# Who adds the two gathered result rows at the end of a routed decoder layer: VectorE alone, or GpSimd and VectorE in turn

## The chip, the cores and the metric

The kernel runs on one core of a Trainium2 chip. The number that counts is the device time of one execution in microseconds (us). The kernel before took 874.52 us as the median of 3 runs (872.37 to 874.79). One further execution was taken by the hardware profiler; it took 872.26 us, of which the trace shows a span of 870.5 us from the first instruction to the last. Engines are called PE (TensorE), DVE (VectorE), ACT (ScalarE), POOL (GpSimd) and SP (SyncE); SPq and POOLq are their issuing of DMAs and bookkeeping.

## The reference

4096 tokens (64 sequences of 64) of 128 numbers pass through a transformer layer with self-attention, cross-attention and a feed-forward block, and then through a mixture of experts. What matters here is the last step:

```python
def _L0_ffn_ref(x, Wg_s, Wu_s, Wd_s, Wg, Wu, Wd, Wr, rb):
    def _expert(x, Wg, Wu, Wd):
        return jax.nn.silu(x @ Wg.T) * (x @ Wu.T) @ Wd.T
    shared = _expert(x, Wg_s, Wu_s, Wd_s)
    logits = jnp.einsum('bsh,eh->bse', x, Wr) + rb
    probs = jax.nn.sigmoid(logits)
    scores, idx = jax.lax.top_k(probs, TOP_K)          # TOP_K = 2, 8 experts
    cw = (jax.nn.one_hot(idx, E_ROUTED, dtype=x.dtype) * scores[..., None]).sum(-2)
    out = shared
    for e in range(E_ROUTED):
        out = out + cw[..., e:e + 1] * _expert(x, Wg[e], Wu[e], Wd[e])
    return out
...
x = x + jnp.tanh(g_xattn[0]) * _L0_xattn_ref(_layernorm(x, axis=-1), ...)
x = x + jnp.tanh(g_ffn[0]) * _L0_ffn_ref(_layernorm(x, axis=-1), ...)
```

Each token thus gets three things added at the end: the residual with the shared expert (the kernel holds it in `x_gated`), and one weighted row from each of its two chosen experts. All of it is float32.

## The kernel before, in words

The program is written engine by engine. Each engine runs its instructions strictly in the order written, and they meet only by semaphores. There is no scheduler.

Most of the span is a software pipeline over 64 attention slots. It leaves every token's normed row twice in a DRAM table `rows`, sorted by expert. Then 39 blocks of 256 sorted rows each are taken through their expert. For each block, SP loads the rows, PE turns and multiplies them, ACT and DVE do the activation and product, and ACT weights the result. POOL then writes the 256 result rows to the DRAM tensor `y_rows` with two indirect DMAs (`scatter`, L1167). A token's first result row lies in the first half of `y_rows`, its second in the second half.

The tail follows once all scatters have landed. The 4096 tokens are cut into NG = 8 groups of 4 tiles, so a group is 128 partitions x 512 float32 numbers, or 256 KB.

- SP first waits for the scatters (L285), then issues 16 loads (L288): for each group in turn, the first rows into `x_all` and the second rows into `c_all`. `y_in` in the code is this pair of tiles. `y_loaded[g]` counts both loads of group g.
- DVE runs `combine(g)` for g = 0 to 7. It waits for `y_loaded[g]`, adds `c_all` onto `x_all` (L945, the "half sum"), waits for that, and adds the half sum onto `x_gated` (L948, the "final sum", which counts `summed`).
- SP, behind its 16 loads, waits for `summed` group by group and issues one store of 256 KB for each (L291). After the last it waits for all stores, and the program ends.
- POOL has nothing to do after its last scatter; PE and ACT are done before it.

All 24 transfers of the tail, loads and stores, are issued by SP on one hardware queue (q1), in that order.

Of the kernel before, what the change touches and what calls it, by code (L numbers as in the profile page):

```python
# [5 lines left out]
ALU = mybir.AluOpType  # L6
# [11 lines left out]
NG = TOK // GT  # L18
# [44 lines left out]
def network(nc, net, a, out):  # L63
# [11 lines left out]
    with ExitStack() as ctx:  # L75
        sb = lambda name, shape, dt=F32: ctx.enter_context(nc.sbuf_tensor(f"a_{name}", shape, dt))
        fb = lambda name, shape, dt=F32: ctx.enter_context(nc.sbuf_tensor(f"f_{name}", shape, dt))
        sem = lambda name: ctx.enter_context(nc.semaphore(name))
# [42 lines left out]
        y_in = (x_all, c_all)  # L121
# [40 lines left out]
        unit_full, silu_done, silu_half, hid_done, down_full, down_out = (  # L162
            sem(n) for n in ("unit_full", "silu_done", "silu_half", "hid_done", "down_full", "down_out"))
        scattered = [sem(f"scattered{n}") for n in range(YS)]
        y_loaded, half_sum, summed, stored = [sem(f"y_loaded{n}") for n in range(NG)], sem("half_sum"), sem("summed"), sem("stored")

        layer = lambda n: ORDER[n][0]
        tile = lambda n: ORDER[n][1]
# [17 lines left out]
        def first_layer_at(n):  # L186

            return tile(n) if slot(n) and layer(n) == "sa" else None
# [12 lines left out]
        tiles = lambda g: slice(TG * g, TG * g + TG)  # L201
# [530 lines left out]
        def _(dve):  # L732
# [208 lines left out]
                                               scalar=net.ffn_gate[:, 0:1], in1=r[:, tiles(g)], op0=ALU.mult, op1=ALU.add).then_inc(down_out, 1)  # L941

            def combine(g):
                dve.wait_ge(y_loaded[g], 32)
                nc.vector.tensor_tensor(y_in[0][:, tiles(g)], y_in[0][:, tiles(g)], y_in[1][:, tiles(g)], ALU.add).then_inc(half_sum, 1)  # L945
                dve.wait_ge(down_out, shared_down(g) + 1)
                dve.wait_ge(half_sum, g + 1)
                nc.vector.tensor_tensor(r[:, tiles(g)], r[:, tiles(g)], y_in[0][:, tiles(g)], ALU.add).then_inc(summed, 1)  # L948

            for t in STEPS:  # L950
# [7 lines left out]
                n = first_layer_at(t + 5)  # L958
                if n is not None:
                    input_stats(n)  # L960
                n = first_layer_at(t + 4)
# [58 lines left out]
            for g in range(NG):  # L1020
                combine(g)

        @block.gpsimd
        def _(pool):
# [139 lines left out]
            def scatter(b):  # L1164
                pool.wait_ge(down_out, block_down(b) + 1)
                for s in range(2):
                    nc.gpsimd.indirect_dma_start(out=yd, out_offset=bass.IndirectOffsetOnAxis(ap=xs[:, b % XS, s, P:P + 1].bitcast(U32), axis=0),  # L1167
                                                 in_=ys[:, b % YS, s, :], in_offset=None).then_inc(scattered[b % YS], 16)

            for t in STEPS:  # L1170
                n = first_layer_at(t + 5)
# [36 lines left out]
                    send(SEND_STEP[t])  # L1208
            for b in range(NB):
                scatter(b)  # L1210

def program(nc, a, out):
# [74 lines left out]
```

## Time and profile before

| | |
|---|---|
| median of 3 runs (lowest to highest) | 874.52 us (872.37 to 874.79) |
| profiled execution, its own time | 872.26 us |
| its span from first to last instruction | 870.5 us |
| time around the span | 1.76 us |
| busy share of PE, DVE, ACT, POOL | 89%, 72%, 69%, 62% |
| mean granted TensorE clock | 0.968 of full speed |
| DMA, mean over the span | 59.05 MB, 68 GB/s |
| last scatter issued by POOL | 847.46 us |
| first load of the tail issued by SP | 849.83 us |
| last final sum on DVE begins | 865.20 us |

Busy shares are averages over the whole span, and the tail, the last 21 us, looks nothing like them: there PE, ACT and POOL do nothing, while the DMA engines are busy almost throughout. The last slices of the profile's row of engines say it in short: PE 0, DVE 4, POOL 0 in the last fortieth of the span, and 292 GB/s moved.

### The profile page before, as it was taken

What the parts mean: (1) busy time and instruction counts of PE and PEld (TensorE: products, weight loads), DVE (VectorE), ACT (ScalarE), POOL (GpSimd) and SP (SyncE); (2) the same over time, 40 slices, a digit from 0 to 9 for tenths busy, and PEclk for the clock granted to TensorE, in tenths of its full rate; (3) what the DMA queues carried; (4) which work ended last, traced back from release to release, by engine and by line L of the source; (5) the groups of instructions that cost most, each with busy time, mean ns of one, the idle gap of its engine ahead of it and who ended that gap; (6) DMA issues with size and microseconds to landing.
All of it is one profiled execution on the core that took longest, in us unless ns stands there. A gap on an engine that the chain in (4) does not pass through costs nothing.

```text
span 870.5 us, 37255 instructions
## 1 busy us (share of the span) xinstructions
PE 776.4 (89%) x15938; PEld 680.1 (78%) x15938; DVE 626.7 (72%) x1478; ACT 601.9 (69%) x1000; POOL 540.7 (62%) x958
## 2 busy tenths in 40 slices
PE   4889999999999999999999999999985776999950
PEld 3778888888888888899889898898874544899950
DVE  3767778788888977988897887778776555344424
ACT  3667777888888788878888887887884331466630
POOL 2446466666655687678758766766676463377770
PEclk9999999999999999999999999999999798899995
DMA  7594486611100000000000000000000011334328
GB/s 204 215 290 103 102 205 155 164 50 34 31 25 18 13 18 12 7 13 25 6 9 19 18 7 12 18 13 7 12 19 16 19 50 32 86 106 111 108 68 292
DMA packets 75924, 59.05 MB, mean 68 GB/s; under 512 B 6161, under 2 KB 68497, under 8 KB 75505
## 3 DMA queue, kind: packets, MB, share of 16 engines
q1 hardware_dynamic: 71216, 47.21, 19.9%
q0 software_dynamic: 4544, 9.45, 3.2%
q8 instruction: 129, 2.11, 1.0%
q14 instruction: 35, 0.28, 0.1%
HBM read 24.62 MB, written 29.92 MB: 63 GB/s over the span
## 4 chain that ended last, share of the span: by engine, by line
PE 62%; DVE 14%; ACT 13%; issue 5%; POOL 3%; DMA 2%; SPq 0%; POOLq 0%; DVEq 0%
PE ps L33 11%; PE ps L34 10%; PE ps L35 10%; PE ps L405 6%; PE ps L382 5%; PE ps L393 5%; PE ps L416 4%; POOL y_rows L1167 3%; PE ps L420 3%; PE ps L521 3%; PE ps L442 3%; DVE a_o_lo L787 2%; ACT f_h L636 2%; ACT L636 2%; ACT a_prob L617 2%
## 5 line engine op out<-in xcount | busy, mean ns | idle before, releaser
L1086 POOL TENSOR_TENSOR a_prob<-a_prob,a_rtotal 128x512 f32<-128x512 f32 x128 | 134.2, 1069 | 86.2 <-DVE a_rtotal L783 85.7
L787 DVE TENSOR_TENSOR a_o_lo<-ps,a_o_hi 128x1024 f16<-128x1024 f32 x64 | 78.1, 1220 | 51.1 <-ACT a_o_hi L626 51.0
L607 ACT ACTIVATE a_qT<-ps 128x1024 f32<-128x1024 f32 x64 | 65.9, 1029 | 61.4 <-PE ps L35 61.2
L617 ACT ACTIVATE a_prob<-a_prob 128x512 f32<-128x512 f32 x128 | 75.7, 623 | 39.8 <-DVE a_prob L773 39.8
L1167 POOL DMA_INDIRECT y_rows<-a_pT,a_early x78 | 74.7, 957 | 42.6 <-issue 22.3
L773 DVE TENSOR_TENSOR a_prob<-ps,a_top 128x512 f32<-128x512 f32 x128 | 82.5, 686 | 2.2
L382 PEld LDWEIGHTS ps<-a_kT,a_qT 64*64 64x64 f32 x4096 | 73.7, 135 | 12.3 <-issue 8.1
L770 DVE TENSOR_REDUCE a_top<-ps 128x16 f32<-128x1024 f32 x64 | 77.7, 1214 | 7.1 <-PE ps L382 7.1
L382 PE MATMUL ps<-a_kT,a_qT 64*64 64x64 f32 x4096 | 74.1, 219 | 7.0 <-issue 7.0
L1161 POOL DMA_INDIRECT rows<-f_pay,f_at_i x64 | 64.9, 1015 | 21.3 <-issue 15.8
L626 ACT ACTIVATE a_o_hi<-ps 128x1024 f16<-128x1024 f32 x64 | 65.7, 1026 | 17.1 <-PE ps L405 16.7
L778 DVE TENSOR_REDUCE a_total<-a_prob 128x16 f32<-128x1024 f32 x64 | 76.9, 1202 | 0.0
L405 PEld LDWEIGHTS ps<-a_pT,a_v 64*64 64x64 f32 x4096 | 65.6, 135 | 11.3 <-issue 4.2
L405 PE MATMUL ps<-a_pT,a_v 64*64 64x64 f32 x4096 | 74.4, 221 | 0.0
L612 ACT ACTIVATE a_kT<-ps 128x1024 f32<-128x1024 f32 x64 | 65.8, 1028 | 5.9 <-PE ps L35 5.9
L602 ACT ACTIVATE a_v<-ps 128x1024 f32<-128x1024 f32 x64 | 66.1, 1033 | 3.7 <-PE ps L35 3.6
L1048 POOL TENSOR_SCALAR a_in_var<-a_in_mv 128x1 f32<-128x1 f32 x32 | 7.1, 223 | 98.3 <-DVE a_in_mv L753 98.3
L393 PE MATMUL ps<-ident,a_prob 128*128 128x128 f32 x512 | 67.2, 275 | 0.0
L621 ACT ACTIVATE a_pT<-ps 128x1024 f32<-128x1024 f32 x64 | 65.2, 1019 | 2.4 <-PE ps L393 2.0
L931 DVE TENSOR_TENSOR a_prob<-a_qT,ps 128x512 f32<-128x512 f32 x51 | 35.1, 688 | 43.8 <-ACT a_qT L660 43.8
L660 ACT ACTIVATE a_qT<-ps 128x512 f32<-128x512 f32 x51 | 30.5, 597 | 44.6 <-PE ps L35 44.6
L393 PEld LDWEIGHTS ps<-ident,a_prob 128*128 128x128 f32 x512 | 58.8, 143 | 0.1
(220 smaller groups left out, 2812.2 us busy)
## 6 DMA issues: line engine op xcount, KB each, us to landing
rows<-a_early SPq DMA_DIRECT2D x16, 1056.0 KB, 10.3
a_early<-rows SPq DMA_DIRECT2D x39, 132.0 KB, 2.9
a_early<-in_late SPq DMA_DIRECT2D x10, 256.0 KB, 6.0
c_all<-in_ctxT SPq DMA_DIRECT2D x1, 2048.0 KB, 12.7
x_gated<-in_x SPq DMA_DIRECT2D x4, 512.0 KB, 7.7
f_pay<-f_pay SPq DMA_DIRECT2D x32, 64.0 KB, 1.8
x_all<-y_rows SPq DMA_DIRECT2D x8, 256.0 KB, 5.4
c_all<-y_rows SPq DMA_DIRECT2D x8, 256.0 KB, 5.9
```

The source lines that it names most:

```text
L33: nc.tensor.matmul(out, w_hi, x_hi, start=start, stop=False, skip_group_check=True)
L34: nc.tensor.matmul(out, w_hi, x_lo, start=False, stop=False, skip_group_check=True)
L35: return nc.tensor.matmul(out, w_lo, x_hi, start=False, stop=stop, skip_group_check=True)
L382: ins = nc.tensor.matmul(out[cols, r, i, b], qT[rows, 2 * i + c, keys], kT[rows, 2 * i + c, keys], start=False, stop=True, skip_group_chec ...
L393: ins = nc.tensor.transpose(out[:, r, i], prob[:, n % 2, r, i].rearrange("p b s -> p (b s)"), ident[:])
L405: ins = nc.tensor.matmul(out[64 * r:64 * r + 64, b, c8], v[rows, n % 3, 2 * c8 + r], pT[rows, r, i, c], start=True, stop=True, skip_group_ ...
L617: nc.scalar.activation(prob[:, n % 2, r], prob[:, n % 2, r], ACT.Exp, scale=SCALE).then_inc(exp_done, 1)
L770: nc.vector.tensor_reduce(top[:].rearrange("p r g -> p (r g)"), src.rearrange("p r g s -> p (r g) s"), AX.X, ALU.max).then_inc(top_done, 1)
L773: nc.vector.tensor_tensor(prob[:, n % 2, r].rearrange("p i b s -> p (i b) s"), src[:, r], top[:, r].unsqueeze(2).to_broadcast([P, 8, S]), ...
L787: nc.vector.tensor_tensor(o_lo[:].rearrange("p c b s -> p b c s"), pair[2].rearrange("p b (c s) -> p b c s", c=8), o_hi[:].rearrange("p c ...
L1086: nc.gpsimd.tensor_tensor(p, p, rtotal[:, r].unsqueeze(2).to_broadcast([P, 8, S]), ALU.mult).then_inc(prob_done, 1)
L1167: nc.gpsimd.indirect_dma_start(out=yd, out_offset=bass.IndirectOffsetOnAxis(ap=xs[:, b % XS, s, P:P + 1].bitcast(U32), axis=0), in_=ys[:, ...
```

## The change

POOL gets a loop behind its last scatter. For each odd group it waits until both result rows are loaded and adds them, and counts a new semaphore `pool_sum`. DVE adds the two rows of the even groups only, and does all 8 final sums; for an odd group it waits for `pool_sum` first. SP's program is unchanged, and so are PE's and ACT's.

```diff
             def combine(g):
-                dve.wait_ge(y_loaded[g], 32)
-                nc.vector.tensor_tensor(y_in[0][:, tiles(g)], y_in[0][:, tiles(g)], y_in[1][:, tiles(g)], ALU.add).then_inc(half_sum, 1)
+                if g % 2 == 0:
+                    dve.wait_ge(y_loaded[g], 32)
+                    nc.vector.tensor_tensor(y_in[0][:, tiles(g)], y_in[0][:, tiles(g)], y_in[1][:, tiles(g)], ALU.add).then_inc(half_sum, 1)
+                    dve.wait_ge(half_sum, g // 2 + 1)
+                else:
+                    dve.wait_ge(pool_sum, g // 2 + 1)
                 dve.wait_ge(down_out, shared_down(g) + 1)
-                dve.wait_ge(half_sum, g + 1)
                 nc.vector.tensor_tensor(r[:, tiles(g)], r[:, tiles(g)], y_in[0][:, tiles(g)], ALU.add).then_inc(summed, 1)
...
             for b in range(NB):
                 scatter(b)
+            for g in range(1, NG, 2):
+                pool.wait_ge(y_loaded[g], 32)
+                nc.gpsimd.tensor_tensor(y_in[0][:, tiles(g)], y_in[0][:, tiles(g)], y_in[1][:, tiles(g)], ALU.add).then_inc(pool_sum, 1)
```

On DVE, these are the instructions of groups 0 to 3 in the tail before; `x_all` and `c_all` hold the two result rows, `x_gated` the output to be.

```order
L945 TENSOR_TENSOR x_all<-x_all,c_all 128x512 [waits y_loaded0]
L948 TENSOR_TENSOR x_gated<-x_gated,x_all 128x512 [waits half_sum,down_out]
L945 TENSOR_TENSOR x_all<-x_all,c_all 128x512 [waits y_loaded1]
L948 TENSOR_TENSOR x_gated<-x_gated,x_all 128x512 [waits half_sum,down_out]
L945 TENSOR_TENSOR x_all<-x_all,c_all 128x512 [waits y_loaded2]
L948 TENSOR_TENSOR x_gated<-x_gated,x_all 128x512 [waits half_sum,down_out]
L945 TENSOR_TENSOR x_all<-x_all,c_all 128x512 [waits y_loaded3]
L948 TENSOR_TENSOR x_gated<-x_gated,x_all 128x512 [waits half_sum,down_out]
```

Now DVE has these for the same four groups.

```order
L946 TENSOR_TENSOR x_all<-x_all,c_all 128x512 [waits y_loaded0]
L951 TENSOR_TENSOR x_gated<-x_gated,x_all 128x512 [waits down_out,half_sum]
L951 TENSOR_TENSOR x_gated<-x_gated,x_all 128x512 [waits down_out,pool_sum]
L946 TENSOR_TENSOR x_all<-x_all,c_all 128x512 [waits y_loaded2]
L951 TENSOR_TENSOR x_gated<-x_gated,x_all 128x512 [waits down_out,half_sum]
L951 TENSOR_TENSOR x_gated<-x_gated,x_all 128x512 [waits down_out,pool_sum]
```

The half sums of the odd groups are gone from DVE, four of 16 instructions in the whole tail. The half sum of an even group now stands behind a final sum that waits for POOL.

On POOL, these were the last instructions before: scatters (L1167) and the end of the program.

```order
L1167 DMA y_rows<-a_pT,a_early 12288x128
L1167 DMA y_rows<-a_pT,a_early 12288x128 [waits down_out]
L1167 DMA y_rows<-a_pT,a_early 12288x128
L1167 DMA y_rows<-a_pT,a_early 12288x128 [waits down_out]
L1167 DMA y_rows<-a_pT,a_early 12288x128
L75 UNCONDITIONAL_BRANCH
```

Now the last scatters (numbered L1170 in the changed file) are followed by four adds.

```order
L1170 DMA y_rows<-a_pT,a_early 12288x128 [waits down_out]
L1170 DMA y_rows<-a_pT,a_early 12288x128
L1216 TENSOR_TENSOR x_all<-x_all,c_all 128x512 [waits y_loaded1]
L1216 TENSOR_TENSOR x_all<-x_all,c_all 128x512 [waits y_loaded3]
L1216 TENSOR_TENSOR x_all<-x_all,c_all 128x512 [waits y_loaded5]
L1216 TENSOR_TENSOR x_all<-x_all,c_all 128x512 [waits y_loaded7]
L75 UNCONDITIONAL_BRANCH
```

Nothing on POOL moved ahead of or past a scatter; the adds only come behind the last one. The last group, 7, is one of POOL's.

## Rows read from the trace of the kernel before

**Rows 1.** Chain that ended last, 849 to 871 us: start, us, what.
```profile
by line: DVE x_gated L948 22.0%; DMA c_all<-y_rows 21.9%; DVE x_all L945 19.9%; DMA y_rows<-a_pT,a_early 10.1%; SPq L288 5.5%; issue 3.4%; DVEq L947 0.7%; SPq L285 0.2%
...
851.17 4.83 DMA c_all<-y_rows
...
856.02 0.70 DVE x_all L945
856.72 0.03 issue
...
856.81 0.69 DVE x_gated L948
857.51 0.61 DVE x_all L945
```

**Rows 2.** Instructions in order of time, tail: start, us, engine, line [idle before].
```profile
847.46 0.96 POOL L1167 DMA_INDIRECT y_rows<-a_pT,a_early  x1 [0.31 <-issue]
849.83 0.34 SPq L288 DMA_DIRECT2D x_all<-y_rows  x1
...
856.02 0.69 DVE L945 TENSOR_TENSOR x_all<-x_all,c_all 128x512 f32<-128x512 f32 x1 [1.02 <-DMA c_all<-y_rows]
...
857.60 0.43 SPq L288 DMA_DIRECT2D c_all<-y_rows  x1
...
864.41 0.68 DVE L945 TENSOR_TENSOR x_all<-x_all,c_all 128x512 f32<-128x512 f32 x1
865.20 0.69 DVE L948 TENSOR_TENSOR x_gated<-x_gated,x_all 128x512 f32<-128x512 f32 x1
```

**Rows 3.** Stretches of 1 us: busy by engine, granted clock, DMA share, GB/s.
```profile
850.00:851.00 1.00, 0.00 (x0) 0.00 (x0) 0.00 (x0) 0.00 (x0) 0.00 (x0) 0.50 0.07 12
851.00:852.00 1.00, 0.00 (x0) 0.00 (x0) 0.00 (x0) 0.00 (x0) 0.00 (x0) 0.50 0.90 281
...
859.00:860.00 1.00, 0.00 (x0) 0.00 (x0) 0.90 (x2) 0.00 (x0) 0.00 (x0) 0.50 1.05 404
...
868.00:869.00 1.00, 0.00 (x0) 0.00 (x0) 0.00 (x0) 0.00 (x0) 0.00 (x0) 0.50 1.14 342
869.00:870.00 1.00, 0.00 (x0) 0.00 (x0) 0.00 (x0) 0.00 (x0) 0.00 (x0) 0.50 0.31 91
```

**Rows 4.** DMA issues by line, first and last load: count, KB, us to landing.
```profile
x_all<-y_rows SPq DMA_DIRECT2D x1, 256.0 KB, 2.8
...
c_all<-y_rows SPq DMA_DIRECT2D x1, 256.0 KB, 6.5
```

**Rows 5.** Line 291, first and last store: issue duration ns, issue start; landing.
```profile
L291 SPq DMA_DIRECT2D out<-x_gated x1: 432/432/432, 858.1 to 858.1; - x1
DMA to landing us min/median/max: 6.7/6.7/6.7
...
L291 SPq DMA_DIRECT2D out<-x_gated x1: 556/556/556, 866.0 to 866.0; - x1
DMA to landing us min/median/max: 4.1/4.1/4.1
```

**Rows 6.** Groups of POOL instructions, forms apart; then line 1086's durations.
```profile
L1055 POOL TENSOR_TENSOR x_all<-x_all,wide_ca_bo 128x128 f32<-128x128 f32 x32 | 14.8, 461 | 0.0
...
L1048 POOL TENSOR_SCALAR a_in_var<-a_in_mv 128x1 f32<-128x1 f32 x32 | 7.1, 223 | 98.3 <-DVE a_in_mv L753 98.3
...
L1086 POOL TENSOR_TENSOR a_prob<-a_prob,a_rtotal x128: 1031/1042/1330, 26.2 to 649.9; 128x512 f32<-128x512 f32 x128
```

**Rows 7.** Line 744's durations; DVE and POOL instructions near 188 and 120 us.
```profile
L744 DVE SCALAR_TENSOR_TENSOR late_lo<-a_early,late_hi x20: 411/582/1267, 119.7 to 310.8; 128x256 f16<-128x256 f32 x20
...
188.43 1.27 DVE L744 SCALAR_TENSOR_TENSOR late_lo<-a_early,late_hi 128x256 f16<-128x256 f32 x1
...
187.28 2.13 POOL L1086 TENSOR_TENSOR a_prob<-a_prob,a_rtotal 128x512 f32<-128x512 f32 x2
...
119.70 0.42 DVE L744 SCALAR_TENSOR_TENSOR late_lo<-a_early,late_hi 128x256 f16<-128x256 f32 x1
...
119.70 1.33 POOL L1086 TENSOR_TENSOR a_prob<-a_prob,a_rtotal 128x512 f32<-128x512 f32 x1 [3.47 <-DVE a_rtotal L783]
```

More of the change, by code:

```diff
@@ L164, in network @@
         scattered = [sem(f"scattered{n}") for n in range(YS)]
-        y_loaded, half_sum, summed, stored = [sem(f"y_loaded{n}") for n in range(NG)], sem("half_sum"), sem("summed"), sem("stored")
+        y_loaded, half_sum, pool_sum, summed, stored = [sem(f"y_loaded{n}") for n in range(NG)], sem("half_sum"), sem("pool_sum"), sem("summed"), sem("stored")
         layer = lambda n: ORDER[n][0]
```

## The prediction, made before the changed kernel ran

> **What bounds the kernel now.** The change touches only the last 21 us, so the question is what sets the end there. I read the chain that ended last first, because it names DVE. In the stretch from 849 to 871 us, final sums (line 948) hold 22.0% of the chain and half sums (line 945) 19.9% [rows 1]. From 856.02 us on it steps from one DVE add to the next, with no wait for data in between. Read alone, this says: DVE is the bound, so take work off it.
>
> The instructions in order of time weaken that. DVE waited 1.02 us for the rows of group 1 (loaded at 851.17 + 4.83 = 856.00 us) and has run since [rows 1, 2]. The last of the 16 loads was issued at 857.60 us and took 6.5 us to land, so group 7 was complete at 864.1 us [rows 2, 4]. DVE began its half sum of group 7 at 864.41 us [rows 2]. So at the end of the loads DVE was only 0.3 us behind the data. Six groups arrived in 864.1 - 856.0 = 8.1 us, 1.35 us each; a group costs DVE 0.70 + 0.70 = 1.40 us (856.81 and 857.51 are the starts of two consecutive adds, and 856.02 and 856.81 of two dependent ones, 0.79) [rows 1]. DVE and the loads keep step almost exactly.
>
> The third view is that of the stretches. From 851 us the DMA engines are taken up: share 0.90 at 851, 1.05 at 859 and 1.14 at 868 us, and 0.31 in the last stretch [rows 3]. They don't pause. The stores tell in which order the bytes go. The first store was issued at 858.1 us and landed 6.7 us later, at 864.8 us; the last was issued at 866.0 us and landed 4.1 us later, at 870.1 us [rows 5]. The first store thus landed 0.7 us behind the last load, although it was issued only 0.5 us after it, and the eight landed at a mean distance of (870.1 - 864.8) / 7 = 0.76 us. 262,144 bytes in 0.76 us are 345 GB/s, which is the 342 GB/s of the stretch at 868 us [rows 3]. This is one queue, served in order: 16 loads, then 8 stores, with no gap. The end is 864.1 + 8 x 0.76 = 870.2 us, by bytes alone. The chain showed DVE because it follows the last semaphore, not because DVE was late.
>
> **How much slack has the last store?** The first load of the tail found an empty queue. It was issued at 849.83 us, bytes flowed from about 851.0 us (12 GB/s before, 281 after), and it landed 2.8 us after its issue [rows 2 to 4]. The last store took 4.1 us, so 4.1 - 2.8 = 1.3 us of that was waiting behind other stores. It can be issued as late as 866.0 + 1.3 = 867.3 us before the end moves. Its final sum began at 865.20 us and took 0.69 us, ending at 865.89 us [rows 2]; the issue followed 0.1 us later. So the final sum of group 7 may end at 867.2 us for nothing.
>
> **The change part by part.** Four half sums leave DVE: 4 x 0.70 = 2.8 us of its work. By itself this moves only the times at which stores are issued, and issued stores wait in the queue.
>
> Four adds of 128x512 appear on POOL. POOL issued its last scatter at 847.46 us and has nothing else, so it waits ready from 848.4 us [rows 2]. The trace shows no add of two full float32 tiles of this size there. The nearest row is line 1086: same size and type, in1 repeated along the row, 1.042 us in the median [rows 6]. Adds of two full tiles of a quarter of the size take 0.461 us, and the smallest operation 0.223 us [rows 6]; 0.223 + 4 x (0.461 - 0.223) = 1.18 us. If nothing of the 0.461 us were a fixed part, it would be 1.84 us. I take 1.04 us, the row of the same size, and keep 1.18 and 1.84 us for the range. None of these is below DVE's 0.69 us.
>
> Two waits are added. DVE's final sum of an odd group waits for POOL, and behind it stand the half sum and the final sum of the next even group, and so the stores of both. Nothing else waits there. Without any interference, with 0.1 us for a handoff (0.79 - 0.69 within DVE [rows 1]):
> - Group 1: loaded 856.0, POOL until 857.1, final sum until 857.85 us, against 857.50 us before. Even group 2, loaded at 857.35 us, starts 0.4 us late.
> - Groups 3 and 5 repeat this with arrivals at 858.7 and 861.4 us. DVE catches up in each pair of groups, as a pair asks 3 x 0.7 = 2.1 us of it and arrives in 2.7 us.
> - Group 7: loaded 864.1, POOL until 865.2, final sum until 865.95 us, against 865.89 us before.
>
> That is the core of it. The last group is POOL's, and it arrives at 864.1 us; behind it come 1.04 + 0.1 + 0.69 us whatever DVE did before. The last store is issued at 866.1 us instead of 866.0, 1.2 us ahead of the 867.3 us that count. The change of time is 0.
>
> **Interference.** Both engines will now add at the same time. What that does, the trace shows elsewhere. DVE's line 744 reads two tiles of SBUF and takes 0.411 us at best and 1.267 us at worst [rows 7]. At 188.43 us it started in the second of two POOL multiplies that lasted until 189.41 us, and ended at 189.70 us: 1.27 us. At 119.70 us both engines started together; there DVE kept its 0.42 us, and POOL took 1.33 us instead of 1.04 us [rows 6, 7]. Whoever is second waits for about all of the first. So in the tail, POOL's add and DVE's would go in turn.
>
> The Trainium skill says this too: by "SBUF — State Buffer" (section "Who interferes with whom") a VectorE instruction with two SBUF inputs and a GpSimd instruction that reads SBUF exclude each other, the later one blocking fully. By that rule, the trace agrees: the 1.27 us at 188.43 us are a full block. By the rule the sum is the one below, 0 to 0.3 us; by the durations alone it was 0.
>
> With turns taken: group 3's add waits for DVE's final sum of group 2 and ends at 860.25 us; group 5's slips between two adds of group 4 and holds the second, which ends at 863.25 us; group 7's starts behind the half sum of group 6 at 864.5 us, ends at 865.5 us, and holds the final sum of group 6, which ends at 866.15 us. The final sum of group 7 ends at 866.8 us, or at 867.05 us if DVE wins the last race. Both are before 867.2 us. The forecast stays at 0, with 0.3 us for what remains of such small delays.
>
> **The rivals.**
> - *The turns make the last store late.* If no add of the two engines from 856.0 us on overlaps another: 4 x 1.04 on POOL, 10 x 0.69 on DVE, 14 gaps of 0.07 us, together 12.1 us, until 868.1 us. The store is issued at 868.2 and lands 2.8 us later, at 871.0 us: +0.9 us. With 1.18 us per POOL add it is 868.7 and 871.6 us: +1.5 us. For it: the rows of line 744. Against: part of POOL's work falls where DVE waits for it anyway, and the arrivals have gaps. (The Trainium skill's page "SBUF — State Buffer", section "Who interferes with whom", speaks for this rival.)
> - *POOL's add is slow and in turns.* With 1.84 us the same sum is 856.0 + 7.4 + 6.9 + 1.0 = 871.3 us, landing at 874.2 us: +4.1 us, slower by 0.5%. It decides from 0.3% = 2.6 us on, which needs about 1.5 us per add. Against: a POOL operation of exactly this size reads 1.042 us.
> - *The chain is right and DVE is the bound.* Then 4 x 0.70 = 2.8 us go, to 871.7 us on the median, just over 0.3%. Against: the data of group 7 come at 864.1 us, and the stores leave the queue at a fixed distance.
> - *The whole run wanders.* Three runs spread over 2.4 us, 0.28%; a median may move by 0.3% with the tail unchanged.
>
> **How the numbers follow.** The sum is made on the profiled execution: a span of 870.5 us plus 1.76 us around it, 872.26 us, which is 2.3 us (0.26%) below the median of 874.52 us, so it is one of the low runs. Its change carried to the median gives 874.52 + 0.1 = 874.6 us. A measurement of this kernel can tell about 0.3%, 2.6 us, from no change. Chances: forecast 0.63, last store late 0.24, slow POOL 0.04, DVE the bound 0.03, wandering 0.06, both ways alike. The first two lie within 0.3%. Faster 0.05, within 0.3% 0.88, slower 0.07. The range is set by the spread of runs (872.4 to 874.8 us) and the +1.5 us of the late store: 871.9 to 876.4 us.
>
> **What would show it right or wrong.** In the changed profile the last load should still land near 13.5 to 14.3 us after the first is issued, the stores should still land 0.76 us apart, and the DMA engines should stay taken up to within 1.5 us of the end. POOL's four adds should read 1.0 to 1.4 us, the longer ones where they overlap an add of DVE; DVE's adds that meet POOL should read over 0.69 us. The last store should be issued 16.2 to 17.5 us after the first load (16.2 now). I am wrong if the last store's landing takes 3 us or less, with a DMA share that sags ahead of it: then the adds set the end. I am wrong the other way if the span shrinks by 2 us and the stores land closer together than 0.76 us.

## The result and the profile after

The changed kernel took 877.24 us as the median of 18 runs (874.06 to 881.89), beside 874.53 us for the kernel before (18 runs, 867.87 to 876.31). The ratio is 1.0039, with a 95% interval of 1.0023 to 1.0054. It is slower by 0.4%, and the time lies above the top of the predicted range. The profiled execution took 876.23 us with a span of 874.5 us, against 872.26 and 870.5 us: 4.0 us more.

The first look is at DVE and POOL in order of time, in the kernel after (start, us, engine, line, and idle time before with its releaser). Line 951 is the final sum on DVE, 1216 POOL's add.

```profile
856.42 1.26 POOL L1216 TENSOR_TENSOR x_all<-x_all,c_all 128x512 f32<-128x512 f32 x1 [7.90 <-DMA c_all<-y_rows]
...
859.05 0.69 DVE L951 TENSOR_TENSOR x_gated<-x_gated,x_all 128x512 f32<-128x512 f32 x1
859.12 1.74 POOL L1216 TENSOR_TENSOR x_all<-x_all,c_all 128x512 f32<-128x512 f32 x1 [1.43 <-DMA c_all<-y_rows]
860.89 0.69 DVE L951 TENSOR_TENSOR x_gated<-x_gated,x_all 128x512 f32<-128x512 f32 x1 [1.15 <-POOL x_all L1216]
...
864.95 1.52 POOL L1216 TENSOR_TENSOR x_all<-x_all,c_all 128x512 f32<-128x512 f32 x1 [0.92 <-DMA c_all<-y_rows]
865.39 1.63 DVE L951 TENSOR_TENSOR x_gated<-x_gated,x_all 128x512 f32<-128x512 f32 x1
```

An add of POOL alone takes 1.26 us; one that starts 0.07 us behind an add of DVE takes 1.74 us. In the last pair POOL is first, and DVE's add, 0.69 us alone, takes 1.63 us. The engines take turns, as in [rows 7]. But look at the ends: DVE's last add is over at 867.6 us, POOL's at 864.95 + 1.52 = 866.5 us. The span ends at 874.5 us. Seven microseconds are left in which no engine computes, where the kernel before had 4.6 us (865.9 to 870.5).

The last store answers to [rows 5]. The view is line 291 in the kernel after, its last issue: duration in ns, start, time to landing.

```profile
L291 SPq DMA_DIRECT2D out<-x_gated x1: 372/372/372, 867.7 to 867.7; - x1
...
DMA to landing us min/median/max: 3.3/3.3/3.3
```

It was issued 1.7 us later than before and landed at 871.0 us, 0.9 us later than the 870.1 us of before. So the stores don't explain 4.0 us. The rest is at the end of the program, where each engine waits until its own work is done (DRAIN) and then meets the others. The profile gives these instructions line 75, that of the `with` that encloses all engines' programs. First the kernel before, then the kernel after: operation, count, duration in ns (lowest, median, highest), start.

```profile
L75 POOLq DRAIN  x1: 14715/14715/14715, 841.5 to 841.5; - x1
L75 DVEq DRAIN  x1: 703/703/703, 865.2 to 865.2; - x1
L75 SPq DRAIN  x1: 7/7/7, 870.3 to 870.3; - x1
```

```profile
L75 POOLq EVENT_SEMAPHORE  x2: 17/17/17, 874.3 to 874.4; - x2
L75 POOLq DRAIN  x1: 9337/9337/9337, 864.9 to 864.9; - x1
L75 DVEq DRAIN  x1: 1155/1155/1155, 866.5 to 866.5; - x1
L75 SPq DRAIN  x1: 7/7/7, 871.1 to 871.1; - x1
...
SPq L75 <- PEq L75: 3.3, 1, 3.3
```

### The profile page after: what moved, and what is told of

It is laid out like the page before. It is cut to its first block, busy times and chain, and to the rows that moved or that the text cites. A ratio compares the mean times of both kernels' runs of the same rounds, so it can differ in the third digit from the quotient of the medians.

```text
span 874.5 us, 37255 instructions
## 1 busy us (share of the span) xinstructions
PE 775.7 (89%) x15938; PEld 680.0 (78%) x15938; DVE 625.2 (71%) x1474; ACT 602.9 (69%) x1000; POOL 546.7 (63%) x962
## 4 chain that ended last, share of the span: by engine, by line
PE 66%; DVE 11%; ACT 11%; issue 5%; POOL 3%; DMA 2%; SPq 1%; DVEq 0%
PE ps L33 11%; PE ps L34 11%; PE ps L35 11%; PE ps L405 7%; PE ps L382 5%; PE ps L393 5%; PE ps L416 4%; PE ps L420 3%; PE ps L521 3%; PE ps L442 2%; POOL y_rows L1170 2%; ACT f_h L636 2%; ACT L636 2%; DVE a_o_lo L787 2%; ACT a_prob L617 1%
## 5 line engine op out<-in xcount | busy, mean ns | idle before, releaser
L1170 POOL DMA_INDIRECT y_rows<-a_pT,a_early x78 | 74.7, 957 | 42.5 <-issue 21.4
```

## The experiments

Two theories. **Theory A:** POOL's closing drain takes 7.8 us behind its last work, was hidden, and now sets the end. **Rival B:** the adds of the two engines take turns, the last store comes late, and that is the cost. To take out what varies before the tail, I compare in each profile the time from the issue of the first load of the tail to the end of the span: 870.5 - 849.8 = 20.7 us before, 874.5 - 849.9 = 24.6 us after.

**POOL only waits.** The kernel before, with one line:

```diff
             for b in range(NB):
                 scatter(b)
+            pool.wait_ge(summed, NG)
```

> The kernel before; POOL, behind its last scatter, only waits until all 8 final sums are done (about 16.1 us after the first load is issued), and executes nothing. Theory A (POOL's closing drain, which in both traces ends 7.8 us after POOL's last instruction, is what the changed kernel exposes). If the 7.8 us belong to the drain whenever it begins, it begins with the wait's end at 866.0 and ends at 873.8 us: the span grows by 3.4 us. If they run from POOL's last executed work, the scatter that ends at 848.4 us, they are over before: span unchanged, drain under 1 us. Rival B (the adds of the two engines take turns, and the late last store costs the 2.7 us): unchanged, since no add moves.

Measured: ratio 1.0034 (1.0010 to 1.0058), 875.9 - 850.8 = 25.1 us. Line 75 of this kernel, and SP's wait there (us in total, times, longest):

```profile
L75 POOLq DRAIN  x1: 7752/7752/7752, 867.9 to 867.9; - x1
L75 SPq DRAIN  x1: 7/7/7, 872.0 to 872.0; - x1
...
SPq L75 <- PEq L75: 3.9, 1, 3.9
```

No add moved, POOL computed nothing, its last scatter had ended 18.5 us before, and the drain still took 7.75 us. It is the drain's own time, whenever it begins. Rival B can't make this slower, and it is as slow as the changed kernel. The tail is 4.4 us longer than before where 3.4 us were expected; 0.8 us of it is that SP was done 21.2 us after the first load instead of 20.5 us, though no add and no transfer of the tail was changed. More on this below.

**POOL does one tiny operation last.** As above, and a `memset` of one column behind the wait.

> The kernel before; POOL waits until all 8 final sums are done and then sets one number per partition of an unused tile to zero. No add moves, DVE's and SP's programs are as before. Theory A: POOL's work ends at about 866.2 us, its drain at 874.0 us, the span grows by 3.5 us, ratio 1.004, although the stores land at 870.1 us as before. Rival B (turns and a late last store): no change, ratio 1.000. Rival C (two adds at a time disturb the DMA stream): no change.

Measured: 1.0037 (1.0018 to 1.0055), 876.6 - 851.5 = 25.1 us; the drain took 7.9 us, the memset, 0.10 us, included. The same. Rival C of the expectation, that two adds at a time disturb the transfers, would give no change here either, and falls with B.

**POOL takes only two early groups.** (The count for which DVE waits on `half_sum` is adapted too, not shown.)

```diff
-                if g % 2 == 0:
+                if g not in (1, 3):
...
-            for g in range(1, NG, 2):
+            for g in (1, 3):
```

> The changed kernel with POOL adding only the rows of groups 1 and 3, DVE those of the other six and all final sums. Theory A: POOL's last add ends at about 861 us, its drain at about 868.8 us, before the last store lands at 870.1 us or later; the 3.3 us of the drain are gone. What is left is the delay of DVE: in the trace of the changed kernel the final sum of group 3 begins 1.3 us later than before, and DVE with 1.40 us per group against 1.35 us per arrival does not make it up, so the last store is issued at about 867.3 us: 0 to +0.5 us, ratio 1.000 to 1.001. Rival B (turns are the whole cost, 2.7 us): with half of the adds on POOL about half of it, +1.3 us, ratio 1.0015; the span then ends where the stores end, late.

Measured: 1.0003 (0.9982 to 1.0024), 874.8 - 854.0 = 20.8 us. POOL's second add ended at 863.17 + 1.34 = 864.5 us and its drain at 863.1 + 9.2 = 872.3 us, 2.3 us before SP was done:

```profile
L75 POOLq DRAIN  x1: 9157/9157/9157, 863.1 to 863.1; - x1
L75 SPq DRAIN  x1: 7/7/7, 874.6 to 874.6; - x1
```

Two of the four adds are still on POOL, DVE still finishes later (16.5 us after the first load against 16.1 us), and the loss is gone.

**The even groups on POOL.** The changed kernel with the parities swapped (`g % 2 == 1` on DVE, `range(0, NG, 2)` on POOL), so that POOL's last add is group 6.

> The changed kernel with the parities swapped: POOL adds the rows of groups 0, 2, 4 and 6, DVE those of 1, 3, 5 and 7 and all final sums. POOL's last add begins at about 13.1 us after the first load is issued, when group 6 is complete, and takes 1.26 to 1.76 us. Theory A (the closing drain sets the end): the drain ends 7.8 us later, at 22.2 to 22.7 us after the first load, against 20.7 us for the program's end in the kernel before and 24.6 us in the changed one: the span 1.5 to 2.0 us over before, ratio 1.002. Rival B (turns of the adds and a late last store set it): the same number of adds take turns, so the same 2.7 us as the changed kernel, ratio 1.003 to 1.004.

Measured: 1.0028 (1.0005 to 1.0051), 871.2 - 848.2 = 23.0 us, so 2.3 us over before where A expected 1.5 to 2.0 us. POOL's last add ended at 861.71 + 1.50 = 863.2 us, the drain at 861.7 + 9.3 = 871.0 us, and SP waited 2.1 us:

```profile
L75 POOLq DRAIN  x1: 9312/9312/9312, 861.7 to 861.7; - x1
L75 SPq DRAIN  x1: 7/7/7, 869.1 to 869.1; - x1
...
SPq L75 <- PEq L75: 2.1, 1, 2.1
```

The drain is again 7.8 us and ends 22.9 us after the first load, 0.2 us later than A allowed, as POOL's last add ended that much later than forecast. The interval of the ratio would allow B's figure too. The profile tells them apart: SP was done at 20.9 us, and what follows is the wait for POOL.

**A drain ahead of the adds.** The changed kernel, with all four adds on POOL:

```diff
             for b in range(NB):
                 scatter(b)
+            nc.gpsimd.drain()
             for g in range(1, NG, 2):
```

> The changed kernel with a drain of POOL between its last scatter and its first add. Theory A1 (the 7.8 us belong to the indirect DMAs that POOL issued, paid once): the early drain takes from 848.5 to about 856.3 us, just when group 1 is complete, and the closing one under 1 us; the span ends where the stores end, +0.6 to +1.0 us over before, ratio 1.001. Theory A2 (any drain of POOL behind work takes 7.8 us): the early one and the closing one both take it, and the time is that of the changed kernel, +2.7 to +4 us, ratio 1.004. Rival B: as the changed kernel too, but with a short closing drain.

Measured: 0.9997 (0.9970 to 1.0023), 872.9 - 851.8 = 21.1 us. The early drain (line 1214), POOL's last add, and line 75:

```profile
L1214 POOLq DRAIN  x1: 14135/14135/14135, 844.0 to 844.0; - x1
...
866.59 1.75 POOL L1217 TENSOR_TENSOR x_all<-x_all,c_all 128x512 f32<-128x512 f32 x1 [1.12 <-DMA c_all<-y_rows]
...
L75 POOLq DRAIN  x1: 1854/1854/1854, 866.5 to 866.5; - x1
L75 SPq DRAIN  x1: 7/7/7, 872.7 to 872.7; - x1
```

The last scatter ended at 850.4 us and the early drain at 858.1 us: 7.8 us, under the wait for group 1, whose add began at 858.59 us as its rows landed. The closing drain ends at 868.35 us, with POOL's last add (866.59 + 1.75 = 868.34 us): it costs nothing. So A1 of the expectation holds and A2 doesn't. All four adds of POOL and their turns are in this kernel, and the loss is not.

**Both once more, on one chip.**

> The changed kernel as it is, beside the same with the early drain and on the same chip. Theory A (the closing drain): ratio 1.004 to before; from the issue of the first load to the end of the span 24.6 us, against 20.7 us before, with 3.3 us between the last store's landing and the end.

> The changed kernel with the drain of POOL ahead of its adds. Theory A: 21.1 us from the first load to the end, ratio 1.000 to before and 2.5 to 3.5 us below the changed kernel. Rival B (turns of the adds and the late last store): no better than the changed kernel.

Measured: the changed kernel 878.62 us, ratio 1.0020 (0.9994 to 1.0046), 875.4 - 851.2 = 24.2 us, with 3.6 us of SP's waiting at the end. With the early drain 875.56 us, ratio 0.9988 (0.9968 to 1.0008), 875.1 - 854.1 = 21.0 us. They differ by 3.1 us in the medians. In these runs the interval of the changed kernel reaches down to no change, so its 1.004 rests on the 18 runs of the result and on the profiles.

**What the late last store costs.** The profiles together answer this, in us after the issue of the first load. "Done" is the start of SP's drain. The first row has the seven kernels whose adds are those of before (the kernel before, the two in which POOL only waits or sets one column, and the four with further drains below). The second has the changed kernel and the one with the early drain, each twice. The two kernels that divide the adds in another way are left out.

| adds | last load landed | last final sum ends | last store's landing takes | SP done |
|---|---|---|---|---|
| all on DVE | 14.3 to 15.3 | 16.1 to 17.2, mean 16.6 | 4.0 to 4.1 | 20.5 to 21.5, mean 20.9 |
| odd groups on POOL | 14.4 to 14.9 | 17.3 to 17.7, mean 17.6 | 2.9 to 3.3 | 20.5 to 21.2, mean 20.9 |

The final sum ends 1.0 us later, and SP is done at the same time. Among kernels with the same tail SP's end differs by 1.0 us, so the 0.7 us between the changed kernel's first profile (21.2 us) and the kernel before (20.5 us) can't be put down to the late store.

**What sets the drain's length.** Four kernels, each the kernel before with further drains. In the texts D1 is "7.8 us behind any indirect DMA", D2 "by the number of indirect DMAs since the drain before", and D3 "once in a program".

> The kernel before with a drain of POOL behind the scatters of the 30th of 39 blocks, so that 64 + 60 = 124 of the 142 indirect DMAs stand ahead of it and 18 behind. Read is the length of both drains, each from the end of POOL's last work ahead of it. D1 (a drain behind any indirect DMA takes 7.8 us): 7.8 and 7.8 us. D2 (it takes 7.8/142 = 0.055 us for each since the drain before): 6.8 and 1.0 us. D3 (7.8 us are paid once in a program): 7.8 and under 0.1 us.

> As the one with the drain behind the 30th block, with the drain behind the 38th: 140 indirect DMAs ahead, 2 behind. D1: 7.8 and 7.8 us. D2: 7.7 and 0.1 us. D3: 7.8 and under 0.1 us.

> The kernel before with a drain of POOL between the 64 indirect DMAs that send rows to the experts and the 78 scatters. D1: 7.8 and 7.8 us. D2: 3.5 and 4.3 us. D3: 7.8 and under 0.1 us.

> The kernel before with drains of POOL behind the scatters of blocks 5, 10 and 20, beside the closing one: 74, 10, 20 and 38 indirect DMAs since the drain before (64 of the 74 are the sends). If a drain's length goes by that number alone, on the line through the two short ones measured so far (2 DMAs 1.38 us, 18 DMAs 2.04 us: 1.3 + 0.041 each), the four are 4.3, 1.7, 2.1 and 2.9 us. If it goes by the number with another slope beyond some length (78 DMAs took 6.43 us), the 38 take 3 to 4 us. If something else sets it (how busy POOL was ahead of it), they don't rise with the number.

Each drain was read from the end of POOL's work ahead of it to its own end:

| indirect DMAs since the drain before | kernel | drain, us |
|---|---|---|
| 0 (four adds) | early drain, closing one | 0.0 |
| 2 | drain at block 38, closing | 1.4 |
| 10 | four drains, second | 3.0 |
| 18 | drain at block 30, closing | 2.0 |
| 20 | four drains, third | 2.1 |
| 38 | four drains, closing | 3.2 |
| 64 | drain behind the sends, first | 5.3 |
| 74 | four drains, first | 6.1 |
| 78 | drain behind the sends, closing | 6.4 |
| 124 | drain at block 30, first | 6.3 |
| 140 | drain at block 38, first | 7.6 |
| 142 | kernel before | 7.8 |

D1 and D3 are out. The drain is longer behind more indirect DMAs, but the length is neither proportional to their number, as 2 take 1.4 us, nor on the line I gave: for 10, 20, 38 and 74 it expected 1.7, 2.1, 2.9 and 4.3 us, and 3.0, 2.1, 3.2 and 6.1 us came out. The 10 stand above the 20, and the 124 below the 78. Bytes, and the time since the drain before, rise along with the number in this table, and no run separates them. That time alone doesn't make a drain long is shown by the first row: 0.0 us, 10 us after the early drain. What the drain does in its 7.8 us stays open. It doesn't wait for POOL's transfers to land: SP issues the first load of the tail only when all scatters have landed, at 850.8 us where POOL only waits, and the drain there began at 867.9 us and still took 7.75 us.

A drain between scatters is not free, as the scatters behind it wait. With the drain at block 30, POOL issued nothing for 7.0 us; the first load of the tail was issued at 858.5 us there, at 856.4 us with the drain at block 38 and at 863.8 us with four drains, against 848.2 to 854.1 us in the others. These were profiled once each and not timed further (881.4, 879.8 and 886.4 us; 875.2 us with the drain behind the sends).

## Why the prediction was wrong, step by step

- **"The end is 864.1 + 8 x 0.76 = 870.2 us, by bytes alone."** Right for the kernel before. Where the drain is hidden, the span ends 20.7 to 21.7 us after the first load, and the forecast of an unchanged end holds for SP's work (see the table). But it is the end of SP's work, and the prediction took it for the end of the program. This step failed, together with the next.
- **"POOL ... has nothing else, so it waits ready from 848.4 us."** In the changed kernel POOL did stand ready for group 1. What failed is "has nothing else": in the kernel before, POOL drained until 856.2 us, and by giving it adds the change moved that drain from under the loads to behind the last add. The sum put this term at nothing, without a reason: 7.8 us from 866.5 us on, of which 3.3 us stick out behind SP's 871.1 us. The prediction priced each new instruction and each wait, and not what the engine does once it has run out of instructions. No rival named it; the "last store late" rival asked for +0.9 to +1.5 us by another route.
- **POOL's add, taken as 1.04 us.** It took 1.26 us alone, 0.2 us more than the row of that size and near the 1.18 us worked out from the small ones. With turns it took up to 1.76 us, where 1.0 to 1.4 was announced.
- **Turns of the adds.** Right in kind, and in size to 0.1 us. The last final sum was forecast to end 2.7 to 2.95 us after group 7 is complete. It was complete at 858.0 + 6.9 = 864.9 us and the sum ended at 867.6 us: 2.7 us. In the other three profiles with these adds it was 2.9 to 3.0 us.
- **The last store has 1.3 us of slack.** It fits. In the seven kernels with the adds of before, the last store's landing takes 4.0 to 4.1 us, so it always stood in the queue for about 1.2 us. With the odd groups on POOL it is issued 1.0 us later in the mean, its landing takes 2.9 to 3.3 us, and SP is done no later. The slack is then nearly used up: a landing of 3 us or less was announced as the sign that the adds set the end, and two of the four profiles are at 2.9 and 3.0 us. The scatter of 1.0 us hides what that may cost.
- **DVE is not the bound.** Right for the end: DVE finishes 1.0 us later and SP doesn't. With the drain out of the way the ratio is 0.9997 and 0.9988, both within the noise. No run has DVE finish earlier than before, so that nothing was to be gained is argued from this slack, not shown.
- **The signs.** In the changed profile the last load landed 14.9 us after the first was issued (13.5 to 14.3 announced), the last store was issued at 17.8 us (16.2 to 17.5), and the stores landed (871.0 - 865.0) / 7 = 0.86 us apart (0.76). The first miss has nothing to do with the change, as the load lands at 14.3 to 15.3 us in kernels with the same tail; one profile was too few for bounds that narrow. The DMA engines were to be taken up to within 1.5 us of the end; the last bytes landed at 871.0 us, 3.5 us before it, because of the drain.
- **The chances.** 0.07 stood on slower, carried by a slow POOL add and by wandering, neither of which it was. (The chances listed for the single outcomes add up to 0.06 for faster and 0.87 for within 0.3%, not 0.05 and 0.88, and the 0.1 us added to the median has no source.) The sign of what was left out could have been known: an engine idle for the last 22 us was given the last work but one.

No version found here beats the kernel before; the early drain only brings the changed one back to it.

## What to carry to other kernels

An engine is finished when its closing drain is, not when its last instruction is. Before you give work to an engine that stands idle at the end, look in the profile at the drains of the program's end, for when that engine's drain ended and how long it took behind its last work, and add that behind the new work. If a GpSimd that has issued indirect DMAs must work late, drain it by hand where it is waiting anyway. And before you relieve an engine, look whether its output would only wait longer in a queue.

## What the runs showed of the hardware that was not expected

- POOL's drain took 7.75 us after 142 indirect DMAs even when it had been idle for 18.5 us, 1.4 us after two, and 0.0 us after none but four adds. The drains of PE, ACT and DVE ended with their last instruction, within 0.1 us.
- The Trainium skill's page "VectorE: DVE Perf Modes" (section "The DRAIN you can't avoid") gives about 12 ns for the drains of the runtime's preamble and postamble, on all five engines. The drains here have line 75 of the kernel itself, and that figure can't be carried over to them: SP's took 7 ns, POOL's 7.75 us.
- A POOL add and a DVE add of two float32 tiles block each other in either order: POOL 1.26 us becomes 1.74 us, DVE 0.69 us becomes 1.63 us.
